# Sixteen cross-attention and expert batches on one core: queries made ahead from a transposed x, deviation applied later

## The chip, the cores and the metric

The kernel runs on one core of a Trainium2 chip. The metric is the device time of one execution in microseconds (us). The engines are TensorE (PE, matrix products and transposes into PSUM), VectorE (DVE), ScalarE (ACT), GpSimd (POOL) and SyncE (SP, which here only issues transfers). Each runs its own stream of instructions in program order; semaphores are the only ties between them. Everything is float32 except the signs, which are bf16.

## What is computed

Sixteen batches of 256 tokens with 256 features; each batch has a context of 77 keys. One layer of cross-attention with 16 heads of 16 columns, sparsemax in place of softmax, then an expert layer in which each token picks two of eight experts, and a shared expert on top.

```python
def sparsemax(x):                       # the reference sorts; the kernel iterates on tau
    ...
    return jnp.clip(x - tau, 0.0)       # tau so that each row sums to 1
qh = _split_heads(layernorm(x) @ Wq + bq)
kh, vh = _split_heads(ctx @ Wk + bk), _split_heads(ctx @ Wv + bv)
attn = sparsemax(einsum('bhqd,bhkd->bhqk', qh, kh) * 16 ** -0.5)
x = x + (attn @ vh) @ Wo + bo
h = layernorm(x)
...                                     # top 2 of 8 by logits + lb_bias, sigmoid weights, normalized
x = x + sum_e w_e * (relu(h @ w1_e) ** 2 @ w2_e) + relu(h @ cfc) ** 2 @ cproj
```

Sparsemax needs, for each row of 77 scores, the tau at which the parts above it sum to 1. The kernel takes a first tau from the eight largest scores, then three rounds of Newton's method and a last step; a verdict on the sums decides whether a loop of spare steps runs.

## The kernel before

A batch is two tiles (t = 0, 1) of 128 tokens. Batches are pipelined over turns. In the turn of batch b, DVE works on the scores of b (the new batch, parity p), ends the rounds of b-1 (mid, parity q), does the norm and routing of b-2 (late) and the expert gates of b-2 and b-3 (old). Each engine's order is written out by hand: `fill()` for the first seven batches, `turn()` for the rest, once per engine.

The path of one batch:
- `new_stats` (DVE, mean and variance of x), `new_rstd` (POOL, L318: 1/deviation and shift), `new_norm` (ACT, L552: normalized x), `new_turned` (PE transposes L1033, ACT copies L582), `new_queries` (PE products L1043, ACT adds bq, L587), `new_scores` (PE L1052, ACT L594 scales by 16^-0.5 and writes S).
- `new_tau` (DVE, L1621: 16 MAX8 for each tile), a guess on POOL, then rounds r = 0 to 2: POOL subtracts tau from S (`subtract`, helper line L346), ACT takes signs (L603), DVE sums the magnitudes (`round_sum`, L1632), adds up the signs (`round_fold` L1646, `round_count` L1652) and steps (`round_step`, L1655 to L1668, the last operation gives tau). `round_lean` (L1641) is a 32-column operation that uses tau. Round 3 has relu on ACT (L612), `last_sum` (L1672) and `last_step` (L1679).
- `mid_subtract` (POOL), `mid_attention` (ACT), `mid_magnitude` (DVE, L1689), `mid_verdict`, `late_verdict` (L1709, reads a count that PE makes in `late_unsettled`) and `late_settle` (the branch, L1717). PE's `late_pieces` (L1091, 20 records of transposes of attn) wait for that branch.
- `late_heads` (PE, L1103), ACT's copy, `late_output` (PE, L1121), `late_residual` (DVE, L1757), `late_stats` (DVE), `late_rstd` (POOL), `late_norm` (ACT), `late_turned`, `late_route`, `late_gate`, `late_weights`, `late_weight_roots` (POOL, L414), `late_roots` (PE transposes the weights, ACT copies them).
- SP's `spread_weights` (L253) stores the transposed weights in DRAM and reads them back on all partitions; the first gate (`old_gates` i = 1, L1799) waits for that. Then nine experts: `layer1` (PE, L1151), gate, square (ACT, L670), `layer2` (PE, L1164), in groups of four records each; `old_finish` (DVE, L1807), `store` (SP, L264).

SP's own order in a turn is `place_values`, `load_x(b + 2)`, `spread_weights(b - 1)`, `store(b - 2)`; each waits for what it needs and holds up those behind it. `load_x` (L248) waits for the normalized x and for `new_residual` (POOL, L336: x plus bo), since both read the buffer that it fills.

POOL's order in a turn is residual, norm of the late batch, round 2, routing, round 3, keys, attn, round 0 of the next batch, deviation, round 1.

## Time and profile before

| | us |
|---|---|
| three runs | 806.54, 810.07, 810.37 |
| median | 810.07 |
| span of the profiled execution | 806.7 |
| PE busy | 748.7 (93%) |
| DVE busy | 629.3 (78%) |
| POOL busy | 524.8 (65%) |
| ACT busy | 464.8 (58%) |

Busy is the time in which at least one instruction of an engine runs. Records of PE overlap, so a group's length is read from its start to the start of the next group. Rows of a timeline give start, duration, engine, line, operation, output and inputs, and how many instructions are merged; in brackets stands the idle time before a row and who ended it. The chain of waits is followed back from the last instruction to what released it, step by step. Code lines are those of the kernel before.

### The profile page before, as it was taken

The page shows a single profiled execution, that of the slowest core. Times are in us where ns is not written, and L with a number is a line of the kernel's source. Part 1 is how long each engine was busy: PE and PEld are TensorE (multiplying, and loading weights), DVE is VectorE, ACT ScalarE, POOL GpSimd, SP SyncE. Part 2 cuts the span into 40 slices and gives each one's busy share as a digit, 9 for nine tenths or more (in the row PEclk, how much of TensorE's full clock was granted, in tenths as well). Part 3 has the DMA queues.
Part 4 walks back from the last instruction along what each step waited for, and adds up shares of the span by engine and source line. Part 5 has one row for each costly group of instructions (what it writes and reads, how often), then busy time and mean ns, then how long its engine had stood idle before and what let it go on. Part 6 is the DMA issues. An engine that isn't in the chain of part 4 may idle for free.

```text
span 806.7 us, 14068 instructions
## 1 busy us (share of the span) xinstructions
PE 748.7 (93%) x4512; PEld 612.7 (76%) x4512; DVE 629.3 (78%) x1827; ACT 464.8 (58%) x778; POOL 524.8 (65%) x585
## 2 busy tenths in 40 slices
PE   5457798899999999999999999999999999999998
PEld 4345676677887878788787878888887878787887
DVE  2877688698979889798979798897989797883221
ACT  3455475566657575666666575766666665655221
POOL 1767676767767767867687677768676777673100
PEclk9888998999999999999999999999999999999999
DMA  9310020101020001201020100201020101101010
GB/s 272 119 21 14 1 61 15 67 14 55 17 56 30 30 37 20 68 27 53 18 71 14 66 15 9 67 28 53 19 70 27 54 16 20 42 14 66 2 66 13
DMA packets 41050, 34.81 MB, mean 43 GB/s; under 512 B 23409, under 2 KB 38926, under 8 KB 38926
## 3 DMA queue, kind: packets, MB, share of 16 engines
q1 hardware_dynamic: 39713, 33.45, 13.7%
q10 hardware_dynamic: 1261, 0.44, 0.3%
q8 instruction: 36, 0.59, 0.3%
q14 instruction: 40, 0.33, 0.1%
HBM read 28.30 MB, written 4.33 MB: 40 GB/s over the span
## 4 chain that ended last, share of the span: by engine, by line
DVE 43%; POOL 23%; issue 16%; PE 14%; ACT 3%; DVEq 1%; DMA 0%; POOLq 0%; ACTq 0%
POOL over L346 15%; DVE fsum L1632 9%; DVE top L1625 7%; PE y_ps L1164 6%; DVE fold_a L1646 5%; PE h_ps L1151 5%; DVE g L1799 3%; POOL roots L414 3%; POOL attn L346 2%; DVE lean L1641 2%; DVE fsum L1672 2%; ACT over L612 2%; DVE fold_b L1652 1%; DVE unsettled L1703 1%; DVE f_stats L1597 1%
## 5 line engine op out<-in xcount | busy, mean ns | idle before, releaser
L346 POOL TENSOR_TENSOR over<-S,tau 128x1232 f32<-128x1232 f32 x128 | 286.8, 2256 | 109.1 <-DVE tau L1668 106.3
L1164 PE MATMUL y_ps<-w_sb,hid 128*128 128x256 f32 x1152 | 284.7, 383 | 3.6 <-ACT hid L670 2.7
L1151 PE MATMUL h_ps<-x1nT,w_sb 128*128 128x256 f32 x1152 | 286.9, 386 | 0.3 <-DVE g L1799 0.3
L1164 PEld LDWEIGHTS y_ps<-w_sb,hid 128*128 128x128 f32 x1152 | 212.8, 191 | 37.9 <-issue 7.7
L1151 PEld LDWEIGHTS h_ps<-x1nT,w_sb 128*128 128x128 f32 x1152 | 214.0, 192 | 30.4 <-issue 2.6
L610 ACT ACTIVATE signs<-over 128x1232 bf16<-128x1232 f32 x96 | 118.2, 1233 | 71.7 <-POOL over L346 71.1
L1799 DVE SCALAR_TENSOR_TENSOR g<-h_ps,sw_all 128x512 f32<-128x512 f32 x128 | 86.5, 684 | 78.9 <-ACT hid L670 44.2
L1632 DVE TENSOR_REDUCE fsum<-over 128x16 f32<-128x1232 f32 x96 | 137.2, 1429 | 13.7 <-POOL over L346 11.2
L670 ACT ACTIVATE hid<-g 128x512 f32<-128x512 f32 x144 | 89.5, 624 | 83.1 <-PE y_ps L1164 56.0
L346 POOL TENSOR_TENSOR attn<-S,tau 128x1232 f32<-128x1232 f32 x32 | 71.4, 2252 | 42.8 <-DVE tau L1679 42.8
L1625 DVE MAX8 top<-S 128x8 f32<-128x77 f32 x512 | 74.5, 221 | 6.7 <-ACT S L600 6.7
L1672 DVE TENSOR_REDUCE fsum<-over 128x16 f32<-128x1232 f32 x32 | 45.8, 1435 | 36.0 <-ACT over L612 36.0
L1646 DVE TENSOR_TENSOR fold_a<-signs 128x640 bf16<-128x640 bf16 x96 | 53.6, 571 | 2.5 <-ACT signs L610 2.5
L625 ACT ACTIVATE attnT<-s_ps 128x512 f32<-128x512 f32 x64 | 37.8, 593 | 30.4 <-PE s_ps L1091 29.6
L1091 PE MATMUL s_ps<-ident,attn 128*128 128x128 f32 x320 | 44.5, 278 | 8.6 <-DVEq L1717 8.1
L1091 PEld LDWEIGHTS s_ps<-ident,attn 128*128 128x128 f32 x320 | 36.3, 139 | 18.3 <-DVEq L1717 14.2
L612 ACT ACTIVATE over<-over 128x1232 f32<-128x1232 f32 x32 | 39.1, 1229 | 10.7 <-POOL over L346 10.7
L617 ACT ACTIVATE attn<-attn 128x1232 f32<-128x1232 f32 x32 | 39.1, 1230 | 5.6 <-POOL attn L346 5.4
L598 ACT ACTIVATE S<-s_ps 128x936 f32<-128x936 f32 x32 | 30.4, 950 | 19.3 <-PE m_ps L1064 19.3
L1658 DVE TENSOR_REDUCE den<-fold_b 128x32 f32<-128x640 bf16 x48 | 39.3, 818 | 1.2
L1103 PE MATMUL m_ps<-attnT,v_block 128*32 128x256 f32 (+1 forms) x544 | 38.4, 384 | 0.1
L414 POOL TENSOR_TENSOR roots<-roots,exponents 128x6 f32<-128x6 f32 x16 | 25.8, 1613 | 13.4 <-DVE roots L1789 13.4
(106 smaller groups left out, 922.8 us busy)
## 6 DMA issues: line engine op xcount, KB each, us to landing
sw_all<-sw_scratch SPq DMA_DIRECT2D x16, 1024.0 KB, 4.7
x_sb<-in_x SPq DMA_DIRECT2D x16, 256.0 KB, 2.8
w_sb<-in_w SPq DMA_DIRECT2D x2, 2048.0 KB, 12.7
out_y<-wk_sb SPq DMA_DIRECT2D x16, 256.0 KB, 2.1
sw_all<-in_ctx SPq DMA_DIRECT2D x1, 1078.0 KB
v_block<-v_all SPq DMA_DIRECT2D x56, 9.6 KB
wk_sb<-in_wk SPq DMA_DIRECT2D x1, 256.0 KB, 4.4
wq_sb<-in_wq SPq DMA_DIRECT2D x1, 256.0 KB, 4.4
```

What stands on the lines that cost most here:

```text
L346: return pool.tensor_tensor(dst, S[:, p, t, :, 0:NK], tau[:, p, t].rearrange("p (h o) -> p h o", o=1).broadcast_to([P, NH, NK]), ALU.subtract)
L610: act.activation(signs[:, p, t, :, 0:NK], over[:, p, t], ACT.Sign).then_inc(sign_done[p].sem, 1)
L612: act.activation(over[:, p, t], over[:, p, t], ACT.Relu).then_inc(relu_done[p].sem, 1)
L670: act.activation(hid[:, i % 2], g[:, i % 2], ACT.Square).then_inc(hid_ready.sem, 1)
L1091: last = pe.transpose(s_ps[0:rows, i, c % 4 * P:(c % 4 + 1) * P], flat[:, c * P:c * P + rows], ident[:])
L1151: last = pe.matmul(h_ps[:, i % 2, c, :], w1_sb[:, e, k, c * P:(c + 1) * P], x1nT[:, p, k, :], start=(k == 0), stop=(k == KC - 1))
L1164: last = pe.matmul(y_ps[:, t, :], hid[:, i % 2, c, t * P:(t + 1) * P], w2_sb[:, e, c, :], start=(i == 0 and t == 0 and c == 0), stop=(i == ...
L1625: last = dve.max(top8[:, t, h], S[:, p, t, h, 0:NK])
L1632: dve.tensor_reduce(fsum[:, p, t * NH:(t + 1) * NH], over[:, p, t], AX.X, ALU.add, apply_absolute_value=True).then_inc(f_summed[p].sem, 1)
L1646: dve.tensor_tensor(fold_a[:, p, t], signs[:, p, t, :, 0:SW // 2], signs[:, p, t, :, SW // 2:], ALU.add).then_inc(signs_folded[p].sem, 1)
L1672: dve.tensor_reduce(fsum[:, p, t * NH:(t + 1) * NH], over[:, p, t], AX.X, ALU.add).then_inc(f_summed[p].sem, 1)
L1799: dve.scalar_tensor_tensor(g[:, i % 2], h_ps[:, i % 2], 0.0, sw_all[:, p, e:e + 1, :].broadcast_to([P, KC, TOK]), ALU.max, ALU.mult).then_ ...
```

## The change

The query product is made from x itself, not from the normalized x. The host gives a second copy of x, transposed (`x_turned`). The columns of Wq are centred once at the start: PE averages them, DVE subtracts the average, so the product of any x with Wq no longer holds x's mean. What is left of the norm is a factor for each token, 1/deviation. It is applied where ACT scales the scores; the bias is multiplied by the deviation and added to the query.

- Batches 0 and 1 ("direct"): PE adds the bias by a product with a diagonal of deviations (`new_diag`), ACT copies.
- Batches 2 to 15 ("raw"): their products are made during the fill, between the pairs' context products. Six batches stay in SBUF (`q_raw`); eight go to DRAM and are read back on SP's queue from batch 8 on, four turns ahead. In the batch's turn DVE adds bias times deviation (`new_queries`, two operations with a pointer scalar). The deviations reach all partitions through DRAM, on ACT's queue (`store_root`, `spread_root`).
- Gone: `new_norm`, `new_turned` on PE and ACT, `new_queries` on PE and ACT.
- The weights' loads on SP are split and mixed with loads of `x_turned` and stores of raw queries.
- The orders of all engines are written anew.

```diff
+DIRECT = 2
+HELD = 6
+RAW = tuple(range(DIRECT + HELD, 16)) + tuple(range(DIRECT, DIRECT + HELD))
+TURNED = 4
...
         @block.sync
             def load_x(b, p):
-                sp.wait_ge(xn_ready.sem, xn_ready.at(b - 2))
+                sp.wait_ge(veps_ready.sem, veps_ready.at(b - 2))
                 sp.wait_ge(xb_ready.sem, xb_ready.at(b - 2))
...
+            def load_turned(j):
...
+                sp.wait_ge(raw_done.sem, raw_done.at(j - TURNED))
+                sp.dma_start(xT_slots[raw_slot(j)], chunked(x_turned[RAW[j]])).then_inc(xT_loaded[raw_slot(j)], 16)
...
                     spread_weights(b - 1, q)
+                if DIRECT + HELD <= b + 4 < NB:
+                    load_raw(b + 4)
                 if old:
                     store(b - 2)
...
+            load_turned(12)
+            load_turned(13)
+            sp.dma_start(w2_sb[:, 4:E], w2[4:].rearrange("e (k p) n -> p e k n", p=P)).then_inc(w_ffn, 16)
             for b in range(NB + 2):
...
         @block.gpsimd
             def turn(b, p, q, ahead, new, mid, late, old, aged):
-                if old:
-                    new_residual(b - 3, q)
+                if late:
+                    new_keys(b - 2)
                 if aged:
                     late_rstd(b - 4)
...
                     subtract(b - 3, q, 3, 0)
                     subtract(b - 3, q, 3, 1)
-                if late:
-                    new_keys(b - 2)
-                if old:
+                    new_residual(b - 3, q)
                     mid_subtract(b - 3, q, 0)
...
         @block.scalar
+            def take_raw(j):
+                home = staged[j] if j < SPILLED else q_raw[:, RAW[j] - DIRECT]
+                act.wait_ge(raw_done.sem, raw_done.at(j))
+                act.activation(home, raw_bank(j).rearrange("p (k n) -> p k n", k=KC), ACT.Copy).then_inc(raw_taken.sem, 1)
...
+            def spread_root(b):
+                act.wait_ge(root_stored.sem, root_stored.at(b - DIRECT))
+                act.wait_ge(q_taken.sem, q_taken.at(b - 1))
+                act.dma_start(root_all[:], root_dram.rearrange("(a p) t -> a (p t)", a=1).broadcast_to([P, TOK])
+                              ).then_inc(root_spread.sem, 16)
...
             def new_scores(b, p, t):
-                               ACT.Copy, scale=DH ** -0.5)
+                               ACT.Copy, scale=ln_rstd[:, p, t:t + 1])
...
         @block.tensor
+            def raw_queries(j, c):
...
+                pe.wait_ge(xT_loaded[raw_slot(j)], raw_loads(j))
+                pe.wait_ge(raw_taken.sem, raw_taken.at(j - (2 if j < TWO_BANKS else 1)))
...
+                for k in range(KC):
+                    last = pe.matmul(raw_bank(j)[:, c * TOK:(c + 1) * TOK], wq_sb[:, k, c * P:(c + 1) * P],
+                                     xT_slots[raw_slot(j)][:, k, :], start=(k == 0), stop=(k == KC - 1))
...
         @block.vector
+            def new_queries(b):
...
+                dve.wait_ge(root_spread.sem, root_spread.at(b - DIRECT))
...
+                for c in range(KC):
+                    dve.scalar_tensor_tensor(qT[:, c].rearrange("a (t p) -> a t p", t=T), roots_by_tile, bq_sb[:, c:c + 1],
+                                             q_raw[:, (b - DIRECT) % HELD, c].rearrange("a (t p) -> a t p", t=T),
+                                             ALU.mult, ALU.add).then_inc(q_taken.sem, 1)
...
             def turn(b, p, q, ahead, new, mid, late, old, aged):
                 if mid:
                     round_count(b - 1, q, 1)
                     round_step(b - 1, q, 1)
+                    round_lean(b - 1, q, 2)
...
                     round_count(b - 1, q, 2)
                     round_step(b - 1, q, 2)
+                if new:
+                    new_queries(b)
                 if old:
                     old_gates(b - 3, q, 7)
                     old_gates(b - 3, q, 8)
@@
                     last_step(b - 1, q)
-                if ahead:
-                    new_stats(b + 1, q)
-                if mid:
                     mid_magnitude(b - 1, q)
                 if new:
                     new_tau(b, p, 0)
                     new_tau(b, p, 1)
                 if late:
                     old_gates(b - 2, p, 1)
+                if ahead:
+                    new_stats(b + 1, q)
+                if old:
+                    old_finish(b - 3, q)
                 if mid:
                     mid_tolerance_sum(b - 1)
+                if late:
+                    old_gates(b - 2, p, 2)
+                if mid:
                     mid_verdict(b - 1)
+                    late_verdict(b - 1)
+                    late_settle(b - 1, q)
                 if new:
                     round_sum(b, p, 0, 0)
-                if mid:
-                    late_verdict(b - 1)
-                    late_settle(b - 1, q)
-                if late:
-                    old_gates(b - 2, p, 2)
...
                     round_step(b, p, 0)
-                if old:
-                    old_finish(b - 3, q)
+                    round_lean(b, p, 1)
                 if late:
                     old_gates(b - 2, p, 3)
-                if new:
-                    round_lean(b, p, 1)
-                    round_sum(b, p, 1, 0)
                 if mid:
                     late_residual(b - 1, q)
                     late_stats(b - 1, q)
                 if new:
+                    round_sum(b, p, 1, 0)
+                    round_sum(b, p, 1, 1)
                     round_fold(b, p, 1, 0)
                     round_fold(b, p, 1, 1)
-                    round_sum(b, p, 1, 1)
```

In DVE's `fill()` of the changed kernel `new_stats(2, 0)` stands between `new_tau(1, 1, 0)` and `last_sum(0, 0, 0)`; before, it stood behind `last_step(0, 0)`. In ACT's turn `store_root(b + 1)` and `spread_root(b + 1)` stand ahead of the signs of round 1, and both evictions of the new scores stand behind both relus. In PE's turn three groups of layer products still stand between the first transposes of attn and the output product, and the scores of the new batch stand behind two groups of `layer2(b - 3, 5)`.

## Rows read from the trace of the kernel before

**Rows 1.** Table by stretches: stretch, length, busy us of each engine, PE clock, DMA, GB/s

```profile
40.00:60.00 20.00, 12.13 (x82) 8.69 (x80) 15.49 (x39) 10.46 (x17) 13.18 (x12) 0.82 0.12 21
...
400.00:500.00 100.00, 98.73 (x601) 81.89 (x601) 87.92 (x253) 62.73 (x104) 72.57 (x79) 1.00 0.12 35
```

**Rows 2.** Chain of waits, one turn: start us, length us, what

```profile
491.86 2.26 POOL over L346
...
501.23 4.47 POOL over L346 x2
...
536.50 2.26 POOL over L346
```

**Rows 3.** Timeline of DVE in the same turn: start us, length us, then the operation

```profile
508.68 0.19 DVE L1679 SCALAR_TENSOR_TENSOR tau<-step,tau 128x32 f32<-128x32 f32 x1
...
516.30 0.68 DVE L1799 SCALAR_TENSOR_TENSOR g<-h_ps,sw_all 128x512 f32<-128x512 f32 x1
...
529.84 0.74 DVE L1757 TENSOR_TENSOR x<-m_ps,xb 128x256 f32<-128x256 f32 x2
...
532.90 1.43 DVE L1632 TENSOR_REDUCE fsum<-over 128x16 f32<-128x1232 f32 x1
534.25 0.48 DVE L1652 TENSOR_TENSOR fold_b<-fold_a 128x640 bf16<-128x640 bf16 x1
```

**Rows 4.** Timeline of PE in the same turn

```profile
502.58 0.38 PE L1040 MATMUL m_ps<-ident,xn 128*128 128x128 f32 x2
502.79 2.76 PE L1164 MATMUL y_ps<-w_sb,hid 128*128 128x256 f32 x12
505.39 1.89 PE L1048 MATMUL m_ps<-xnT,wq_sb 128*128 128x256 f32 x8
507.11 1.03 PE L1151 MATMUL h_ps<-x1nT,w_sb 128*128 128x256 f32 x4
...
520.50 1.09 PE L1091 MATMUL s_ps<-ident,attn 128*128 128x128 f32 x8 [0.51 <-DVEq L1717]
...
527.87 1.89 PE L1121 MATMUL m_ps<-wo_sb,OT 128*128 128x256 f32 x8
529.60 1.03 PE L1151 MATMUL h_ps<-x1nT,w_sb 128*128 128x256 f32 x4
```

**Rows 5.** Timelines of SP and POOL; landing times of the weights' spread

```profile
504.25 0.46 SPq L251 DMA_DIRECT2D x_sb<-in_x  x1
...
507.18 0.35 SPq L260 DMA_DIRECT2D sw_all<-sw_scratch  x1
...
530.61 1.29 POOL L341 TENSOR_TENSOR xb<-x_sb,bo_sb 128x512 f32<-128x512 f32 x1
...
DMA to landing us min/median/max: 4.5/4.7/6.4
```

**Rows 6.** Groups by line: busy us, mean ns; one tile's spread in ns; one POOL subtraction

```profile
L1757 DVE TENSOR_TENSOR x<-m_ps,xb 128x256 f32<-128x256 f32 x32 | 12.0, 415 | 2.7 <-PE m_ps L1121 2.7
...
L1641 DVE SCALAR_TENSOR_TENSOR lean<-tau,S x48: 193/205/2096, 31.4 to 721.7; 128x32 f32<-128x32 f32 x48
...
26.72 2.94 POOL L346 TENSOR_TENSOR over<-S,tau 128x1232 f32<-128x1232 f32 x1
```

**Rows 7.** Fill: DVE's end of batch 0; the load of half the expert weights

```profile
58.22 1.44 DVE L1672 TENSOR_REDUCE fsum<-over 128x16 f32<-128x1232 f32 x1 [4.20 <-ACT over L612]
...
61.85 0.19 DVE L1679 SCALAR_TENSOR_TENSOR tau<-step,tau 128x32 f32<-128x32 f32 x1
...
w_sb<-in_w SPq DMA_DIRECT2D x2, 2048.0 KB, 12.7
```

960 lines of the change are left out of this document (532 added, 428 removed).

## The prediction

> **What bounds the kernel now.** I read the table by stretches first. From 400 to 500 us TensorE (PE) is busy 98.73 us of 100, VectorE (DVE) 87.92, GpSimd (POOL) 72.57 [rows 1]. The easy reading is that PE is full and that whatever leaves PE is won. Then I read the chain of waits. In it one batch's turn repeats: the subtraction that opens sparsemax round 2 starts at 491.86 and again at 536.50 us, so a turn is 44.64 us [rows 2]. Through the steady turns this chain runs mostly over DVE and POOL, with PE only as a visitor. So I read the timelines of DVE and PE inside that turn and looked for a closed loop.
>
> The loop has five legs, and each ends where the next begins:
> - a: round-2 subtraction to round-3 subtraction, 491.86 to 501.23, 9.37 us [rows 2].
> - b: two POOL subtractions, ACT's relu, two DVE sums and the last step of the threshold tau, ending at 508.68 + 0.19 = 508.87: 7.64 us [rows 2, 3].
> - c: on DVE, in program order, from there to the end of the verdict branch; PE's transposes of attn start at 520.50 and wait for just that: 11.63 us [rows 3, 4].
> - d: on PE, transposes, heads and output product, 520.50 to 529.60, and the addition of the residual at 529.84: 9.34 us [rows 3, 4].
> - e: on DVE, residual, statistics, two folds, one sum, count and step, 529.84 to the next round-2 subtraction at 536.50: 6.66 us [rows 2, 3].
>
> They add up to 44.64, the whole turn, and nothing in them is slack. PE's own work is nearly as long: a product of four records follows the next after 0.86 us (529.60 against 527.87 is 1.73 for eight) [rows 4], and PE stands idle only 0.51 us where the transposes wait [rows 4]. So there are two bounds a hair apart: PE's load, and a loop of DVE, POOL and PE in which PE's share is only leg d.
>
> The Trainium skill, "Perfetto Trace Analysis", section "Identifying the Most-Contended Engine", calls matmul busy time a poor measure of how full PE is and asks for the weight loads' busy share instead. Here that share is 81.89 against 98.73 [rows 1]. By matmul busy time the change would give the full gain of the first rival below; by the page's measure PE has room and another engine may decide. The loop that closes on 44.64 without PE's load agrees with the page.
>
> **The change, part by part.**
>
> *Out of each turn.* PE loses two pairs of transposes, 502.79 - 502.58 = 0.21 us each, and the query products, 507.11 - 505.39 = 1.72 [rows 4]: 2.15 us a turn. None of this lies in legs a to e: PE's share, leg d, keeps its 20 transposes of attn, its heads, its output product and, by the new order, three groups of layer products in between, as before. ACT loses three small steps; ACT is not in the loop except for relu. Leg d: 0.
>
> *Into each turn: new_queries on DVE,* two operations of 128x256 directly behind the step that releases the round-3 subtraction. The nearest row is line 1757, 415 ns each with one operand in PSUM [rows 6]. The new ones read two operands from SBUF while POOL wants to read SBUF too. Such an operation of only 32 columns takes 193 ns at least and 2096 at most (line 1641), and a POOL subtraction beside a DVE fold took 2.94 us [rows 6] where two together take 4.47 in the chain [rows 2]. So they keep each other waiting. The bounds for leg b are 0 (POOL goes first) and 0.8 (both DVE operations first); I take one operation, +0.4, because POOL's pow and spreading, which now end a little earlier, still cover the first in part. If the second waits a whole subtraction, gates 7 and 8 follow about 2.2 us later; that is covered, since DVE otherwise waits for relu there.
>
> The Trainium skill, "SBUF — State Buffer", section "SBUF: two separate sides", says that a DVE operation with two SBUF inputs and a GpSimd operation that reads SBUF exclude each other for a whole instruction. The 2096 ns agree. Without such a lock leg b would gain nothing from it, and the sum would be 13 x 0.4 = 5 us lower.
>
> *The order of DVE in leg c.* Out: the sum of 1.35 us (534.25 - 532.90 [rows 3]) that covered PE's count of unsettled rows; the magnitude, which now stands directly behind the last step and meets no POOL work (about 0.65, an estimate from the spread of line 1641 [rows 6]); smaller waits and one scalar operation, about 0.35. In: old_finish, two operations of about 0.34 (as the pair at 529.84 with 0.74 [rows 3]); one more gate, 0.6 (as the 0.68 at 516.30 without its end [rows 3]); PE's count, now uncovered, about 0.4. Leg c: -2.35 + 1.7 = -0.65.
>
> *The order of DVE in leg e.* Before, the round-1 sum of the first tile ran ahead of the residual, while PE finished its output product. Now gate 3, residual and statistics come first and both sums stand behind them. DVE then idles until the output product arrives, and the sum, 1.35 us, is paid after it; 0.33 comes back, since the residual's first tile no longer waits for the second. Leg e: +1.0. This is the term that I trust most: the order is written out, and the output product hangs on leg d.
>
> *The residual on POOL.* new_residual moves from behind round 1 to behind the round-3 subtraction. POOL is idle there, so its 1.29 us [rows 5] cost nothing on POOL. But SP's queue loads the next x only when it is done, and the storing and spreading of the expert weights are queued behind that load. The subtractions end 4.47 us into leg b plus 0.4, the residual 1.3 later: 15.6 us into the turn. From the load's issue to the spread's issue SP took 507.18 - 504.25 = 2.93, and the spread lands 4.5 to 6.4 us later, median 4.7 [rows 5]: at 23.3. The first gate, which waits for it, stood at 516.30, that is 24.4 into the turn [rows 3]; in the new order it could start at 22.6 (508.87 is 17.0 into the turn, + 0.4, + 5.1 for the maxima). Wait: 0.7, of which a part is swallowed by the verdict's own wait for POOL. Behind it on DVE stand statistics, finish and verdict, all in leg c, and PE's transposes wait for them. Bounds 0 to 0.6, and 2.3 more if a spread takes 6.4; I take 0.15 to 0.2, as the verdict's wait is at hand in any case.
>
> *DMAs per turn.* The deviations go to DRAM and back on ACT's queue; ACT waits for the store (at most the 2.93 us that SP's queue took from load to spread [rows 5]) ahead of a sign. The sign is needed only behind the two sums of leg e, 4 us later: 0. From batch 8 on SP loads 256 KB of spilled queries ahead of the output's store; nobody waits for that store soon: 0.
>
> Sum of a turn: 0 + 0.4 - 0.65 + 0 + 1.0 + 0.15 = **+0.9 us**. Thirteen turns (batches 3 to 15) run in the loop: +11.7.
>
> *The fill.* PE gets 14 x 1.72 = 24 us of products of raw x. From 40 to 60 us it is busy 12.13 of 20 and ACT 10.46 [rows 1], so they fit, but not for nothing: products, ACT's evictions and the key and value pairs now form one queue up to batch 1's scores, and relu of batch 0's last round stands behind those on ACT. Before, the first last sum of batch 0 started at 58.22 after 4.20 us of waiting for relu [rows 7]; PE's queue from batch 0's scores at about 17.5 us holds ten raw batches (17.2 us), four pairs' keys and values (about 11), batch 1's own queries (2.6), scores and contexts (about 5): 36 us, so the last scores at 54, ACT's copies of them at 56 and relu's end at 57 to 58, as before within 1 us. New is that the statistics of batch 2 stand ahead of this sum on DVE and wait for a load of x that SP issues only behind the last raw loads and 1 MB of w2. 2 MB take 12.7 us to land [rows 7]; half of it and the loads around it put x at 59 to 60, the statistics end near 61, and the last step, before at 61.85 [rows 7], comes at 64. Fill: +2, bounds -1 and +6. The start itself (means and centring in place of normalizing and turning) is worth 0 within 1. Tail: the same PE work in nearly the same order, 0 within 2.
>
> **The sum.** The profiled execution's span is 806.7 us; the three runs are 806.54 to 810.37, median 810.07, so it is at their lower end. 806.7 + 11.7 + 2 = 820.4. I forecast **820**.
>
> **Rivals.**
> - *PE was the bound.* Then a turn loses 2.15, 13 x 2.15 = 28: 806.7 - 28 + 2 = 781. For it: 98.73 of 100. Against it: the loop closes without PE's load, and the new order lengthens leg e. Chance 0.10.
> - *The loop gets shorter.* The waits of DVE for POOL that the new order avoids (line 1641 went to 2096 ns [rows 6]) free more of DVE than I count, and the output product arrives 1 to 2 us sooner because PE has room. A turn of 43.8 to 44.4 gives 13 x -0.2 to -0.8: 798 to 806. This is the mechanism on the other side; it decides once the residual can start before 35 us into the turn, where DVE is free. Chance 0.13.
> - *Off the loop, and no order matters:* turns as before, the fill +2: 809. Chance 0.17.
> - *The weights' spread comes late in every turn,* at 6.4 instead of 4.7: +1.5 more a turn, 840; or the fill costs +6 and more: 825 to 832. Chance 0.10 beyond 831.
>
> **How the numbers follow.** The forecast's own case, 814 to 831, has 0.50 and with the slow rival 0.60. Range: 793 to 831, which leaves out 0.10 below and 0.10 above; the forecast's own range is 812 to 831. This kernel's measurement tells about 0.5%, some 4 us, from no change: faster 0.23, same 0.17, slower 0.60.
>
> **What would show it.** Right: turns of about 45.5 us between equal points; PE's busy time falling below 97% in the turns and its idle time standing before the attn transposes and the scores; residual on DVE waiting for PE; a first gate that waits for the weights' spread; batch 0's last step near 64. Wrong: turns of 42.5 with PE still without gaps (first rival); a residual that starts as soon as DVE is free (second); or a stretched fill, in which a load of x or a raw load holds DVE or PE for long.

## The result and the profile after

The changed kernel takes **851.72 us** (median of six runs, 844.67 to 853.02); the kernel before took 807.93 in six runs beside them. The ratio is 1.0518, interval 1.0484 to 1.0552: slower by 5.2%, where 820 had been forecast (1.2% over the 810.07 of the three runs known then). The profiled execution has a span of 842.9 us against 806.7. It is the fastest of the six, so the rows below explain 36.2 us of a difference of 44 between the medians; what the longer runs add is taken up with the run of the light products.

The last step of tau closes a batch's sparsemax, so its rows cut the run into stretches. The timeline of DVE, after (start us, length us, engine, line of the changed kernel, operation, output and inputs, how many; in brackets the idle time before it and who ended it), for batches 0, 2, 6 and 15:

```profile
64.29 0.19 DVE L1824 SCALAR_TENSOR_TENSOR tau<-step,tau 128x32 f32<-128x32 f32 x1
...
155.89 0.19 DVE L1824 SCALAR_TENSOR_TENSOR tau<-step,tau 128x32 f32<-128x32 f32 x1
...
355.92 0.19 DVE L1824 SCALAR_TENSOR_TENSOR tau<-step,tau 128x32 f32<-128x32 f32 x1
...
768.36 0.19 DVE L1824 SCALAR_TENSOR_TENSOR tau<-step,tau 128x32 f32<-128x32 f32 x1
```

The same rows of the kernel before, for batches 2, 6 and 15 (batch 0's is in [rows 7]):

```profile
150.64 0.19 DVE L1679 SCALAR_TENSOR_TENSOR tau<-step,tau 128x32 f32<-128x32 f32 x1
...
330.10 0.19 DVE L1679 SCALAR_TENSOR_TENSOR tau<-step,tau 128x32 f32<-128x32 f32 x1
...
731.89 0.19 DVE L1679 SCALAR_TENSOR_TENSOR tau<-step,tau 128x32 f32<-128x32 f32 x1
```

| stretch | before | after | difference | forecast |
|---|---|---|---|---|
| start to batch 0's last step | 61.85 | 64.29 | +2.4 | +2 |
| to batch 2's (two turns) | 88.79 | 91.60 | +2.8 | 0 |
| to batch 6's (four turns) | 179.46 | 200.03 | **+20.6** | 4 x 0.9 = +3.6 |
| to batch 15's (nine turns) | 401.79 | 412.44 | +10.65 | 9 x 0.9 = +8.1 |
| to the end | 74.81 | 74.54 | -0.3 | 0 |

Rows give the starts of the last steps; their ends, 0.19 us later, are used from here on. Of the 22.5 us between 842.9 and the forecast 820.4, 17 lie in the four turns of batches 2 to 6. Those are turns whose orders are written out by hand in `fill()`. Only from batch 7 on does the kernel run the regular `turn()`, which is the one that I had read and priced.

**The regular turn.** The table by stretches, after (stretch, length, busy us of PE, its weight loads, DVE, ACT, POOL, granted clock, DMA share, GB/s), answers [rows 1]:

```profile
40.00:60.00 20.00, 18.84 (x125) 15.10 (x123) 15.20 (x40) 13.19 (x21) 12.77 (x11) 1.00 0.82 271
...
400.00:500.00 100.00, 92.23 (x566) 74.48 (x566) 85.52 (x264) 56.73 (x90) 71.04 (x78) 1.00 0.22 58
```

PE falls from 98.73 to 92.23, and nothing is won by it. POOL's timeline, after, for the turn that answers [rows 2]:

```profile
431.06 4.49 POOL L429 TENSOR_TENSOR over<-S,tau 128x1232 f32<-128x1232 f32 x2 [4.73 <-DVE tau L1813]
...
437.51 1.52 POOL L499 TENSOR_TENSOR roots<-roots,exponents 128x6 f32<-128x6 f32 x1 [0.51 <-DVE roots L1934]
...
440.13 4.83 POOL L429 TENSOR_TENSOR over<-S,tau 128x1232 f32<-128x1232 f32 x2
444.93 1.30 POOL L424 TENSOR_TENSOR xb<-x_sb,bo_sb 128x512 f32<-128x512 f32 x1
```

DVE's timeline, after, from batch 7's last step to batch 8's, answers [rows 3]:

```profile
401.64 0.19 DVE L1824 SCALAR_TENSOR_TENSOR tau<-step,tau 128x32 f32<-128x32 f32 x1
...
408.06 0.69 DVE L1944 SCALAR_TENSOR_TENSOR g<-h_ps,sw_all 128x512 f32<-128x512 f32 x1 [0.87 <-DMA sw_all<-sw_scratch]
...
412.47 0.15 DVE L1854 CAST unsettled_count<-s_ps 1x1 int32<-1x1 f32 x1 [0.72 <-PE s_ps L1184]
...
422.49 0.42 DVE L1902 TENSOR_TENSOR x<-m_ps,xb 128x256 f32<-128x256 f32 x1 [1.69 <-PE m_ps L1230]
423.25 0.42 DVE L1902 TENSOR_TENSOR x<-m_ps,xb 128x256 f32<-128x256 f32 x1 [0.34 <-PE m_ps L1230]
...
425.19 2.77 DVE L1777 TENSOR_REDUCE fsum<-over 128x16 f32<-128x1232 f32 x2
...
439.98 2.87 DVE L1731 SCALAR_TENSOR_TENSOR qT<-root_all,bq_sb,q_raw 128x256 f32<-128x256 f32 x2
...
447.96 0.19 DVE L1824 SCALAR_TENSOR_TENSOR tau<-step,tau 128x32 f32<-128x32 f32 x1
```

PE's timeline, after, the transposes of attn that begin leg d, answers [rows 4]:

```profile
413.98 1.31 PE L1198 MATMUL s_ps<-ident,attn 128*128 128x128 f32 x10 [0.48 <-DVEq L1862]
```

The legs of this turn, cut as in the prediction: c 413.98 - 401.83 = 12.15; d to the residual's start, 422.49, 8.51; e to the next round-2 subtraction at 431.06, 8.57; a to 440.13, 9.07; b to 448.15, 8.02. Sum 46.32, against 44.64. Four of the nine regular turns are quiet, 45.72 to 45.76, with c between 11.55 and 11.59 and the other legs as here; the last is 44.89. SP's timeline, after, shows the spread for which the first gate waits ([rows 5]); the gate starts at 408.06, 5.25 after the spread's issue:

```profile
399.97 0.38 SPq L282 DMA_DIRECT2D x_sb<-in_x  x1
...
402.81 0.34 SPq L311 DMA_DIRECT2D sw_all<-sw_scratch  x1
```

This spread is issued 1.0 us behind the last step (401.83). In the kernel before it was issued 1.7 us ahead of that step (507.18 against 508.87, [rows 3, 5]), and up to 5.4 ahead in other turns: it had landed long before the gate asked for it, even where it took 6.4 us. In the changed kernel, landing times, all spreads (min, median, max):

```profile
DMA to landing us min/median/max: 4.6/4.8/7.2
```

The median is as before, but now nothing covers a slow one. No gate of the kernel before, or of any kernel below with its orders, waits for the spread; with the new orders one to eight gates of a run do.

The group of the added queries, after (busy us, mean ns, idle before), where [rows 6] had only far neighbours:

```profile
L1731 DVE SCALAR_TENSOR_TENSOR qT<-root_all,bq_sb,q_raw 128x256 f32<-128x256 f32 x28 | 43.1, 1580 | 2.7 <-issue 1.4
```

**The fill and the written-out turns.** DVE's timeline, after: the statistics of batch 2 ahead of batch 0's last sum (answers [rows 7]), then one wait in each of the turns 2 to 3, 4 to 5 and 5 to 6:

```profile
59.77 0.43 DVE L1748 BATCH_NORM_STATS2 ln_stats<-x_sb 128x6 f32<-128x256 f32 x1 [4.52 <-DMA x_sb<-in_x]
...
162.81 0.76 DVE L1952 TENSOR_TENSOR wk_sb<-y_ps,x 128x256 f32<-128x256 f32 x2 [3.94 <-PE y_ps L1273]
...
268.88 0.69 DVE L1944 SCALAR_TENSOR_TENSOR g<-h_ps,sw_all 128x512 f32<-128x512 f32 x1 [3.67 <-DMA sw_all<-sw_scratch]
...
315.54 0.69 DVE L1944 SCALAR_TENSOR_TENSOR g<-h_ps,sw_all 128x512 f32<-128x512 f32 x1 [4.22 <-DMA sw_all<-sw_scratch]
```

ACT's timeline, after, the copies of the transposed weights from which those last two waits come:

```profile
261.00 0.36 ACT L747 ACTIVATE swT<-m_ps 8x256 f32<-8x256 f32 x1
...
305.63 0.36 ACT L747 ACTIVATE swT<-m_ps 8x256 f32<-8x256 f32 x1
```

In the regular turn the weights leave SP at 402.81, 1.0 us after the last step. In turn 4 to 5 ACT copies them at 261.00, which is 7.1 after the last step at 253.94, behind the scores of the next batch and two pieces of attention, and SP spreads at 262.72; in turn 5 to 6 the copy stands level with the last step (305.80), and SP spreads at 308.37. The late issue is only part of the two waits: these are also the two slowest spreads of the run, landed 6.1 and 7.15 us after their issue. At the median of 4.8 the gates would have started about 1.3 and 2.4 us sooner (estimates from these rows). In turn 5 to 6 the verdict stands behind the waiting gate on DVE, and PE's transposes of attn behind the verdict; in turn 4 to 5, where the verdict is already done, the rest of round 0 stands behind it. In turn 2 to 3 it is `old_finish` between the two halves of `new_tau` that waits for PE's last expert; the second half starts only at 164.87, 8.8 us after the last step. Before, these turns ran at 44.63 to 45.53; after, 50.50, 47.36, 51.86 and 50.31.

### The profile page after: what moved, and what is told of

It is laid out like the page before. It is cut to its first block and busy times, and to the rows that moved or that the text cites. A ratio compares the mean times of both kernels' runs of the same rounds, so it can differ in the third digit from the quotient of the medians.

```text
span 842.9 us, 14003 instructions
## 1 busy us (share of the span) xinstructions
PE 755.2 (90%) x4468; PEld 608.9 (72%) x4468; DVE 644.6 (76%) x1829; ACT 437.9 (52%) x700; POOL 526.8 (63%) x586
## 5 line engine op out<-in xcount | busy, mean ns | idle before, releaser
L429 POOL TENSOR_TENSOR over<-S,tau 128x1232 f32<-128x1232 f32 x128 | 291.4, 2291 | 143.2 <-DVE tau L1813 138.9
L1260 PE MATMUL h_ps<-x1nT,w_sb 128*128 128x256 f32 x1152 | 290.9, 392 | 23.7 <-DVE g L1944 21.9
L1260 PEld LDWEIGHTS h_ps<-x1nT,w_sb 128*128 128x128 f32 x1152 | 218.6, 195 | 64.8 <-DVE g L1944 26.8
L1791 DVE TENSOR_TENSOR fold_a<-signs 128x640 bf16<-128x640 bf16 x96 | 47.8, 508 | 3.2 <-ACT signs L698 2.3
L715 ACT ACTIVATE attnT<-s_ps 128x512 f32<-128x512 f32 x64 | 35.2, 597 | 26.5 <-PE s_ps L1198 26.4
L1731 DVE SCALAR_TENSOR_TENSOR qT<-root_all,bq_sb,q_raw 128x256 f32<-128x256 f32 x28 | 43.1, 1580 | 2.7 <-issue 1.4
L686 ACT ACTIVATE S<-s_ps,ln_rstd 128x936 f32<-128x936 f32 x32 | 33.1, 1033 | 20.1 <-issue 13.8
L1171 PE MATMUL s_ps<-k_diag,qT 32*128 32x156 f32 x384 | 25.8, 316 | 16.2 <-DVE qT L1731 12.0
```

Source lines behind the costliest of these rows:

```text
L429: return pool.tensor_tensor(dst, S[:, p, t, :, 0:NK], tau[:, p, t].rearrange("p (h o) -> p h o", o=1).broadcast_to([P, NH, NK]), ALU.subtract)
L1260: last = pe.matmul(h_ps[:, i % 2, c, :], w1_sb[:, e, k, c * P:(c + 1) * P], x1nT[:, p, k, :], start=(k == 0), stop=(k == KC - 1))
L1731: dve.scalar_tensor_tensor(qT[:, c].rearrange("a (t p) -> a t p", t=T), roots_by_tile, bq_sb[:, c:c + 1], q_raw[:, (b - DIRECT) % HELD, c] ...
L1791: dve.tensor_tensor(fold_a[:, p, t], signs[:, p, t, :, 0:SW // 2], signs[:, p, t, :, SW // 2:], ALU.add).then_inc(signs_folded[p].sem, 1)
```

## The experiments

**First question: the written-out turns.** Theory A: their orders cost the 20 us, by late waits. Rival: those turns lose because PE still catches up with the raw products. The first kernel moves only the weights' chain of batches 2 to 4 forward, on DVE, POOL, PE and ACT.

```diff
 vector:  round_sum(3, 1, 2, 1)
+         late_weights(2)
          round_fold(3, 1, 2, 1)
          ...
-         late_weights(2)
 gpsimd:
+         late_weight_roots(2)
          subtract(3, 1, 3, 0)
 scalar:
+         late_roots(2)
          sign_or_relu(3, 1, 3, 0)
```

> The changed kernel, with the weights' chain of batches 2 to 4 alone put back to where the steady turn has it (VectorE's sums of roots and GpSimd's powers for batch 2 ahead of round 3, TensorE's transposes of the weights of batches 2 and 3 ahead of the next scores, ScalarE's copy of the turned weights for batches 2, 3, 4 ahead of the last subtraction's relu). Theory A, the written-out orders: in the turns from batch 4 to 5 and from 5 to 6 VectorE's first gate waited 3.7 and 4.2 us for the weights' spread, with round 0 queued behind it; both waits go, the legs from last step to round 1 fall from 19.7 and 22.5 to about 17.6 us, and the span falls by 5 to 8 us from 842.9, to 835 to 838 us. Rival B, the added work of the first turns (the product for 14 batches, its stores and loads): the turned weights come early but the spread is as late as before, or another wait takes its place; within 2 us of 842.9.

Measured: 845.13, ratio 1.0485 [1.0444, 1.0527], span 841.0. Turn 5 to 6 fell from 50.31 to 44.68, so that wait and what hung on it were its whole loss (its spread, issued 1.0 after the last step, also landed in 4.2 us in place of 7.15). But 2 to 3, 3 to 4 and 4 to 5 took 52.49, 48.59 and 50.76: other waits stood right behind, as rival B has it, and the span moved by 1.9 us only. Theory A holds for one turn.

The second kernel uses the regular turn from batch 4 on and leaves the written-out orders of later turns away, on all engines.

```diff
-        def turns(turn):
-            for b in range(7, NB + 4):
+        def turns(turn, first=4):
+            for b in range(first, NB + 4):
...
```

> The changed kernel, with the steady turn's order on every engine from turn 4 on (the written-out orders of the turns after it are dropped; the transfer of batch 4's deviations is issued one place earlier). Theory A, the written-out orders: the turns from batch 3 on, measured last step to last step at 47.4, 51.9 and 50.3 us, all become 45.7 to 46.3 us: 11 to 13 us less, span 830 to 832 us. Rival B, the added work in the first turns: these turns stay at 47 to 50 us, span 838 to 843 us.

Measured: 835.38, ratio 1.0337 [1.0310, 1.0363], span 833.5. Turns 3 to 4, 4 to 5 and 5 to 6 are 46.28, 46.04 and 46.48; 2 to 3, still by hand, is 50.38. Theory A holds for these turns: the same work in the regular order costs 46. Between the ratios, 1.0518 and 1.0337, lie some 15 us.

The third begins at batch 3.

> The changed kernel, with the steady turn's order on every engine from turn 3 on (turn 4 on brought the span from 842.9 to 833.5 us). In the turn from batch 2 to 3 (50.4 us there) TensorE waited 3.3 to 3.8 us for VectorE's queries of batch 3, which the written-out order has behind a sum and a gate, and VectorE then 3.9 to 5.4 us for the end of TensorE's products, with half of the next batch's first guess queued behind that wait. Theory A, the order: this turn falls to about 46.2 us as well, span 828 to 830 us. Rival B, TensorE is still behind with the added products of the first turns: the turn stays at 49 us or above, span 832 to 835 us.

Measured: 836.01 (831.41 to 840.19), ratio 1.0370 [1.0331, 1.0410], span 829.6. Turn 2 to 3 falls to 45.73, as theory A says, and turn 1 to 2 rises from 47.78 in the run above to 49.50: part of the gain is given back one turn earlier. From batch 2 to 6 the four turns now take 183.9, 4.4 more than before in place of 20.6. The profiled run is the fastest of the four; by the medians this kernel is no faster than the one above, and its runs spread as widely as the changed kernel's.

**Second question: the terms of the regular turn.** If leg e's +1.0 comes from the late sums, putting them back must return it.

```diff
                     mid_verdict(b - 1)
+                if new:
+                    round_sum(b, p, 0, 0)
+                if mid:
                     late_verdict(b - 1)
                     late_settle(b - 1, q)
                 if new:
-                    round_sum(b, p, 0, 0)
...
                     old_gates(b - 2, p, 3)
+                if new:
+                    round_sum(b, p, 1, 0)
                 if mid:
                     late_residual(b - 1, q)
                     late_stats(b - 1, q)
                 if new:
-                    round_sum(b, p, 1, 0)
-                    round_sum(b, p, 1, 1)
                     round_fold(b, p, 1, 0)
                     round_fold(b, p, 1, 1)
+                    round_sum(b, p, 1, 1)
```

> The changed kernel, with VectorE's order of the steady turn put back for two sums: round 0's first ahead of the verdict's cast, round 1's first ahead of the residual. Theory C, the sums: the leg from last step to round 1 goes back from 17.6 (up to 18.2) to 17.3 us and the leg from round 1 to round 2 from 11.04 to 10.3 us: 1.0 to 1.3 us in each of the turns from batch 7 on, 8 to 11 us in all, span 832 to 835 us. Rival D, the product of TensorE or the queries on VectorE are what lengthens the turn: legs stay within 0.2 us, span 841 to 843 us.

Measured: 846.57, ratio 1.0486 [1.0443, 1.0528], span 845.1. From round 1 to round 2 the turn takes 10.33 to 10.76 in place of 11.04 (before: 10.30), as expected, and the turns still last 45.6 to 46.2, because the way from the last step to round 1 grew from 17.6 to 18.2; the span that theory C gave did not come. The timeline of DVE of this kernel shows who ends it:

```profile
649.60 0.49 DVE L1791 TENSOR_TENSOR fold_a<-signs 128x640 bf16<-128x640 bf16 x1 [0.74 <-ACT signs L698]
```

ACT's sign of the second tile stands behind a piece's copies that wait for PE's transposes. While DVE's sums were late nobody waited for it. The next kernel moves that sign forward as well (with the regular turn from batch 4).

```diff
                     late_pieces(b - 1, 0, 0)
-                    late_pieces(b - 1, 0, 1)
-                    late_pieces(b - 1, 0, 2)
                 if new:
                     sign_or_relu(b, p, 0, 1)
+                    late_pieces(b - 1, 0, 1)
+                    late_pieces(b - 1, 0, 2)
```

> As the kernel with the steady turn from turn 4 on (span 833.5 us), and in the steady turn the two sums back in their old places as in the run before, and ScalarE's sign of round 0's second half behind the first piece of the transposed attention instead of behind the third. With the two sums alone the leg from round 1 to 2 fell from 11.04 to 10.3 us, but the leg from last step to round 1 rose from 17.6 to 18.2 us, with VectorE's fold waiting 0.74 us for that sign. Theory C: the three orders together are the steady turn's loss but for the queries: 17.3 and 10.3 us, the turn 44.8 us, in 12 turns 14 to 19 us less: span 815 to 820 us. Rival: the sign waits for the verdict all the same and the turn stays at 45.6 us: span 829 to 833 us.

Measured: 840.40, ratio 1.0410 [1.0377, 1.0443], span 839.5. The way to round 1 is 17.36 in the quiet turns, but from round 1 to round 2 it is now 11.55 to 12.1, and the turn is longer than either expectation. The waits of this kernel between 400 and 500 us (engine, what, for whom: us in total, times, longest):

```profile
ACT signs L681 <- DMA root_scratch<-ln_root: 6.2, 2, 3.2
```

This is the deviations' store, priced at 0 "since the sign is needed only behind the two sums of leg e". True, but only as long as those sums stand late: the two terms are not independent.

The kernel after that takes the mends together: regular from batch 3, sums and sign as above, the store behind that sign, and batch 2's statistics behind batch 0's last step.

```diff
                     sign_or_relu(b, p, 0, 1)
+                if ahead:
+                    store_root(b + 1, q)
...
                 new_tau(1, 1, 0)
-                new_stats(2, 0)
                 last_sum(0, 0, 0)
                 last_sum(0, 0, 1)
                 last_step(0, 0)
+                new_stats(2, 0)
```

> The changed kernel with all of its orders that the runs have named put right: the steady turn from turn 3 on (span 829.6 us with that alone), the two sums and the sign of round 0 back in their places, the store of the deviations issued behind that sign instead of right ahead of its own broadcast, and batch 2's statistics behind batch 0's last step. In the run with the sums and the sign back the leg from round 1 to 2 was 11.5 to 12.1 us and ScalarE's sign of round 1 waited 3.1 us for that store's landing in two of two turns looked at. Theory: that wait goes, the leg is 10.3 us and the turn 44.8 us, 13 turns with 1.0 to 1.2 us less; batch 0's last step at 62.3 us instead of 63.7: span 813 to 817 us, still slower than the kernel before. Rival: ScalarE's signs wait for the broadcast's issue or for the transposed attention, the turn stays above 45.5 us: span 824 to 830 us.

Measured: 830.77, ratio 1.0267 [1.0224, 1.0310], span 829.2. Batch 0's last step comes at 60.9, so those statistics were the fill's +2.4. But the gain is gone two turns later: batch 2's last step comes at 158.3, against 158.2 with the regular order alone. The turn is 45.57, not back at before's: the verdict comes at c = 12.1. One turn of 49.45 had a first gate that waited 1.87 us for a spread that took 6.3 to land; the verdict's small operations then fell beside a subtraction of GpSimd, and one of 128x2 elements took 2.21 us.

**The queries on DVE (leg b).** Here the queries get their bias in 8 of 256 columns only.

> The changed kernel, leaving out most of what it computes for the queries of batches 2 to 15: VectorE multiplies and adds 8 of 256 columns, so its output is not the reference's. Theory: VectorE's two operations hold up GpSimd's subtraction of round 3 (4.83 us where it takes 4.46) and nothing else: the leg from round 3 to last step falls from 8.01 to 7.64 us, 5 us less in all, span 836 to 839 us. Rival: they are what fills VectorE, and the turn falls by their whole 2.9 to 3.2 us, span 800 to 810 us. If the leg stays at 8.01 us, it isn't the queries: 842 to 843 us.

Measured, in a single run: 842.77, span 840.9. Leg b falls from 8.02 to 7.64 in every regular turn, which is before's 7.64. The added operations cost 0.38 a turn, forecast 0.4.

**PE as the bound.** In the kernel before, half of the queries' inner sum from batch 2 on, about 0.86 us of PE's work a turn.

```diff
-                for k in range(KC):
+                for k in range(KC if b < 2 else 1):
...
```

> The kernel before, leaving out half of the queries' product on TensorE from batch 2 on (half of the inner sum, 0.86 us a turn), so its output is not the reference's. Loop theory: TensorE doesn't set the turn; it stays at 44.64 us, span 805 to 807 us. Rival, TensorE was the bound: 0.86 us less in each of 14 turns, span 794 to 796 us.

Measured, in a single run: 810.76, span 808.9; the turn is 44.62 against 44.64. PE was not the bound of the turn. (The span is longer by the start: batch 0's last step ended at 64.72 in place of 62.04.)

**Leg a.** It fell by 0.3 where I had forecast 0. The rows of POOL and DVE in the kernel before say why: POOL's last small step on the weights ended at 501.27 (a record's end lies a few hundredths inside the next one), and the round-3 subtraction follows at 501.23 [rows 2], though tau stood at 500.81.

```profile
501.05 0.22 POOL L425 TENSOR_TENSOR sw<-spread 128x16 f32<-128x16 f32 x1
```

```profile
500.62 0.19 DVE L1668 TENSOR_TENSOR tau<-tau,step 128x32 f32<-128x32 f32 x1
```

So the weights were late, not the threshold. The change moves `round_lean` ahead, and the weights start earlier. That alone, in the kernel before, without any of the change's content (the same edit stands in the fill's turns of batches 3 to 5):

```diff
                     round_step(b - 1, q, 1)
+                    round_lean(b - 1, q, 2)
...
                     round_sum(b - 1, q, 2, 1)
-                    round_fold(b - 1, q, 2, 1)
                 if late:
                     late_weights(b - 2)
                 if mid:
-                    round_lean(b - 1, q, 2)
+                    round_fold(b - 1, q, 2, 1)
```

> The kernel before, with the one thing that came out shorter in the changed kernel: VectorE's sums of the roots ahead of the second fold of round 2, and the lean of round 2 right behind the step of round 1. If the leg from round 2 to round 3 fell from 9.37 to 9.08 us because GpSimd's powers for the weights then end ahead of the step (and not because of the queries' leaving), the leg is 9.1 us here too, in 13 turns: 3 to 4 us less than the kernel before, span 803 us. If the queries' leaving did it, the leg stays at 9.37 us and the time at 806 to 808 us.

Measured: **803.56**, ratio 0.9947 [0.9927, 0.9967], span 800.8; leg a is 9.08 and the turn 44.33. Thirteen turns of 0.31 make 4.0 us, about what the ratio says. This is the fastest kernel of the study. POOL's timeline there, weights and subtraction:

```profile
452.19 0.22 POOL L425 TENSOR_TENSOR sw<-spread 128x16 f32<-128x16 f32 x1
452.55 4.46 POOL L346 TENSOR_TENSOR over<-S,tau 128x1232 f32<-128x1232 f32 x2
```

Now the weights end at 452.41 and tau, at 452.47, is the last.

A second step in the same manner cost time instead: the first fold ahead of the second gate, which seemed to wait 1.07 us for PE, and the lean ahead of the second sum.

```diff
                     late_settle(b - 1, q)
+                if new:
+                    round_fold(b, p, 0, 0)
                 if late:
                     old_gates(b - 2, p, 2)
                 if new:
-                    round_fold(b, p, 0, 0)
+                    round_lean(b, p, 0)
                     round_sum(b, p, 0, 1)
                     round_fold(b, p, 0, 1)
                     round_count(b, p, 0)
-                    round_lean(b, p, 0)
```

> The kernel before with the order of the leg from round 2 to 3 as in the run that gave 0.9947 (turn 44.33 us), and in the leg from last step to round 1 VectorE's second gate behind the first fold of round 0 and the lean ahead of the second sum. Both sat between GpSimd's second subtraction of round 0 and the step: the fold took 1.03 us beside GpSimd and let the second sum start 0.26 us late, the lean 0.12 us. Loop theory: the leg falls from 17.33 to 17.0 us, the turn to 44.0 us, 13 turns: 4 us less than with the first leg alone, span 796 to 798 us. If the second sum then waits for something else, 800 to 801 us.

Measured: 818.83, ratio 1.0101 [1.0078, 1.0124], span 818.0; the turn is 45.43. DVE's and POOL's timelines of this kernel:

```profile
435.91 0.15 DVE L1709 CAST unsettled_count<-s_ps 1x1 int32<-1x1 f32 x1
437.06 1.59 DVE L1646 TENSOR_TENSOR fold_a<-signs 128x640 bf16<-128x640 bf16 x1 [1.00 <-DVE unsettled_count L1709]
```

```profile
436.05 2.25 POOL L346 TENSOR_TENSOR over<-S,tau 128x1232 f32<-128x1232 f32 x1
```

Two misreadings. The 1.00 us before the fold is what the branch takes, not a wait for PE, so it stays whatever stands behind it. And the fold, which at this size takes 0.48 [rows 3], takes 1.59 here: it ends at 438.65, and POOL's subtraction ends at 438.30. The gate had filled most of that time: one of its inputs is in PSUM, and beside the same subtraction in the kernel with leg a alone it took 0.69. The Trainium skill, "SBUF — State Buffer", section "SBUF: two separate sides", says that the side that starts second is blocked for the whole instruction of the other; 438.30 + 0.48 = 438.78 agrees with the row to 0.13. This is 0.7 of the turn's 1.1 us; the other 0.4 lies between round 1 and round 2 (10.68 in place of 10.30), where the residual's second half now waits 0.28 us for PE's output product.

**Content or orders?** The last kernel on the regular turn keeps the content of the change (raw products, deviations by DRAM, queries on DVE) and takes before's regular orders on the four engines, with the leg-a edit, from batch 3 on; the store stands behind the sign and the deviations' spread behind the heads.

```diff
                     last_step(b - 1, q)
+                if ahead:
+                    new_stats(b + 1, q)
...
-                if ahead:
-                    new_stats(b + 1, q)
-                if old:
-                    old_finish(b - 3, q)
...
                     round_step(b, p, 0)
+                if old:
+                    old_finish(b - 3, q)
```

> What the change computes with, from turn 3 on, the steady orders of the kernel before on all four engines (in the version that gave 0.9947), with the queries of a turn on VectorE behind the step of round 2, the deviations' store behind ScalarE's sign of round 0's second half and their broadcast behind the heads; in the first turns batch 2's statistics behind batch 0's last step, and TensorE's second half of batch 2's scores right behind the first half. Loop theory: the content costs the turn only GpSimd's wait beside the queries (0.37 us, leg 8.0 us); the other legs are 9.08, 17.3 and 10.3 us, the turn 44.7 us in 13 turns; batch 0's last step at 61 us, the turn from batch 1 to 2 at 46 to 47 us: span 806 to 811 us, about the kernel before. Rival, the content itself makes verdict, transposed attention and residual late: the turn stays at 45.5 us, span 817 to 822 us.

Measured: 817.32, ratio 1.0121 [1.0083, 1.0158], span 815.3. All regular turns but the last are 44.75 to 44.78: 0.43 above the 44.33 of the same orders without the content, of which leg b's 0.37 is most. POOL's timeline of this kernel, two subtractions of one turn:

```profile
409.13 4.50 POOL L429 TENSOR_TENSOR over<-S,tau 128x1232 f32<-128x1232 f32 x2 [3.08 <-DVE tau L1440]
...
418.21 4.83 POOL L429 TENSOR_TENSOR over<-S,tau 128x1232 f32<-128x1232 f32 x2
```

So the content costs 0.4 us a regular turn, and the other 1.0 us of the changed kernel's quiet turn (45.73) is its order. Against the kernel before, 815.3 - 806.7 = 8.6 us are left, of which 6.8 are there at batch 2's last step (157.65 against 150.83). But this kernel has the gain of leg a in it. Against the same orders without the content (span 800.8) it is 14.5: 8.5 at batch 2's last step (149.16 there), 4.4 in the twelve turns up to batch 14's and 1.6 behind it.

**The first turns.** The raw products add work to PE there. With 16 of 256 columns of them in twelve of fourteen batches:

> The changed kernel, leaving out most of TensorE's products of the turned x in the first turns: for 12 of the 14 batches 16 of 256 columns are computed (some 20 us less on TensorE ahead of 110 us), so its output is not the reference's. Theory B for the first turns, the added products: batch 0's last step comes at 62 instead of 64.3 us, batch 1's at 105 instead of 109.3 us and batch 2's at 151 instead of 156 us; span 834 to 838 us. Rival: these are late for other reasons (the late load of x for batch 2, orders on VectorE and GpSimd): within 1.5 us of the changed kernel's, span 840 to 843 us.

Measured, in a single run: 853.31, span 851.5. The last steps of batches 0 to 2 end at 63.70, 108.01 and 155.75, against 64.48, 109.53 and 156.08. The products are not the loss. The run is longer than the changed kernel's profiled one by later turns (4 to 5 took 54.26, 6 to 7 took 50.78), in which first gates waited 4.9 and 2.7 us for spreads that landed 7.35 and 7.0 us after their issue; the second stands in a regular turn. That the changed kernel's own longer runs, up to 853.02, are longer by slow landings too is likely, but there is no profile of one.

Three kernels then move single steps of the first turns, each on top of the one with the old orders. The first moves three places on DVE (`new_stats(3)` behind the step, `old_gates(0, 3)` behind the second `new_tau(2)`, the residual behind the sum).

> The version with the old steady orders (span 815.3 us), and in the first turns three places on VectorE: batch 3's statistics behind batch 1's step of round 2 instead of inside that round, batch 0's third gate behind the second first guess of batch 2 instead of ahead of it, and batch 2's first sum of round 1 ahead of batch 1's residual. In that version batch 2's last step came at 157.65 us, in the kernel before at 150.83: leg a of batch 1 13.93 against 12.43, last step to round 1 18.97 against 17.34, round 1 to 2 11.01 against 10.30 us. Theory, the orders also here: the three legs fall by 1.5, 1.0 and 0.7 us, batch 2's last step comes at 154 to 155 us, the span falls to 811 to 813 us. Rival, the content (queries and products beside the first turns) holds VectorE and TensorE whatever the order: batch 2's last step within 1 us of 157.65, span 814 to 817 us.

Measured: 818.22, ratio 1.0130 [1.0101, 1.0160]. Batch 1's last step comes at 108.0 (109.0 without the edit), but by a start that was 1.0 sooner (batch 0's at 61.3 in place of 62.3), ahead of the edits: turn 0 to 1 is 46.75 in both. And turn 1 to 2 is 50.10 (48.61), and batch 2's last step at 158.1, as the rival had it: DVE had the verdict's sums ready at 117.77 and waited 3.25 us for PE's count.

The second moves that count four groups forward in PE's order.

> The version with the old steady orders (span 815.3 us), and on TensorE the count of batch 1's unsettled rows three products of the layers earlier, right behind the first layer's fourth expert. There VectorE's verdict stood at 119.5 us, and the transposed attention began at 122.3; in the kernel before at 116.55, 11.3 us behind the last step against 13.2. Theory, TensorE's queue: between 100 and 110 us it is busy 6.7 us of 10 (8.9 in the kernel before) as its scores wait for the queries, and the layers that it then has ahead of the count make verdict and round 0's sums late; the turn from batch 1 to 2 falls from 48.6 by 1 to 2 us, span 813 to 814.5 us. Rival, VectorE itself: its verdict stands behind two first guesses and a third gate that waits 2.4 us, so that the count can come no sooner than 119.6; the turn stays within 0.5 us of 48.6, span 815 to 816.5 us.

Measured: 819.78, ratio 1.0134 [1.0101, 1.0167]. Batch 2's last step ends at 159.05, later still: a gate that stands ahead of the verdict on DVE still waits 2.42 us for PE, so the verdict's sums are ready only at 118.39, and PE, which now has the count in front of its next products, stands 2.5 us for them.

The third has both, and ACT's second sign ahead of the first piece.

> The version with the old steady orders (span 815.3 us) with both of the last two changes to the first turns at once, and ScalarE's sign of batch 2's round 0, second half, ahead of the first piece of the transposed attention. With VectorE's order alone its verdict came at 117.7 us but waited 3.25 us for TensorE's count; with the count early alone VectorE's verdict came late by a gate, and its fold then waited 2.4 us for that sign. Theory, three covers one behind another: together GpSimd's second subtraction of round 0 sets the leg from last step to round 1, which falls from 19.0 to 17.7 us or less (20.4 and 21.0 in the two runs); the turn from batch 1 to 2 is 46.5 to 47.5 us, batch 2's last step at 154.5 to 156 us, span 812 to 814 us. Rival, the added work itself: another wait takes their place and batch 2's last step stays at 157 us or later, span 815 to 817 us.

Measured: 817.40, ratio 1.0096 [1.0065, 1.0127], span 815.1. Turn 1 to 2 is 48.81: the way to round 1 falls to 17.82, the way from there to round 2 rises from 11.01 to 12.13. Batch 2's last step ends at 156.30, 1.35 sooner, but 1.26 of that are there at batch 0's last step, ahead of the edits: the two turns together are as long as without them.

So each wait that was taken away showed the next one. Two of these waits have a cause that the expectations did not name, TensorE's clock. In the kernel with the old orders and in the first two of the three, the granted clock was 0.50 to 0.59 from 110 to 115 us, where PE was busy 4.3 to 5.0 of the five, and twelve records of its layer products took 3.65 to 4.44 us in place of 2.75. The table by stretches and PE's timeline of the first of the three:

```profile
110.00:115.00 5.00, 4.27 (x10) 2.83 (x9) 4.93 (x32) 4.31 (x8) 4.50 (x8) 0.50 0.09 10
...
113.29 4.44 PE L1088 MATMUL h_ps<-x1nT,w_sb 128*128 128x256 f32 x12
```

PE's timeline of the third, where the clock was 1.00 from 110 to 120 us:

```profile
113.76 2.75 PE L1088 MATMUL h_ps<-x1nT,w_sb 128*128 128x256 f32 x12
...
117.95 2.86 PE L1101 MATMUL y_ps<-w_sb,hid 128*128 128x256 f32 x12
120.64 1.89 PE L1088 MATMUL h_ps<-x1nT,w_sb 128*128 128x256 f32 x8
122.37 2.65 PE L1026 MATMUL s_ps<-ident,attn 128*128 128x128 f32 x20
```

With the slow rows at the length of the fast ones the first kernel's count would come about 2.6 us sooner (an estimate from these rows and the product of four ahead of them, 2.07 against 1.13), most of the 3.25 that DVE waited. In the third kernel neither the gate nor the count is waited for; there the transposes of attn stand behind twenty records of layer products, and begin at 122.37, though DVE's next operation behind the verdict's branch starts at 119.22. In the kernel before four records stand between count and transposes. No run moves them.

What the first turns lose, 5.5 us in this last kernel against before, is partly open: batch 0's last step is 1.0 sooner, turn 0 to 1 is 3.3 longer and turn 1 to 2 is 3.2 longer. Of the edits only that of batch 3's statistics lies in turn 0 to 1, and it left that turn at 46.75; which order would mend it was not found.

## Why the prediction was right in sign and wrong in size

**The step that failed: "Thirteen turns (batches 3 to 15) run in the loop: +11.7."** The steady turn's price was put on four turns whose orders are written out separately. I compared `turn()` with `turn()`, line by line, and `fill()` only up to batch 0's last step. The four turns cost 20.6, not 3.6, and running them in the regular order brought them to about 46 each, 4.4 over before in all, and the span from 842.9 to 833.5 (first turn at 4) and 829.6 (at 3). Some 3.7 us of the 20.6 are two slow landings of the spread on top of its late issue; they cost time because the new orders had taken away what covered them. The diff showed that "the orders of all engines are written anew"; each of those orders had to be asked which DMA its first gate waits for, and what stands ahead of it.

**The term that was mis-sized in the loop: leg c, -0.65.** It came out at -0.07 in the quiet turns and +0.5 in the turn shown. In a quiet turn two waits stood in DVE's new order, 0.60 of the first gate for PE's layer product, which the sum did not have, and 0.69 for the count, which I had put at 0.4. Together they are 0.9 more than forecast, so the rest of leg c came out 0.3 better. DVE's timeline, after, in such a turn:

```profile
592.00 0.69 DVE L1944 SCALAR_TENSOR_TENSOR g<-h_ps,sw_all 128x512 f32<-128x512 f32 x1 [0.60 <-PE h_ps L1260]
...
596.40 0.15 DVE L1854 CAST unsettled_count<-s_ps 1x1 int32<-1x1 f32 x1 [0.69 <-PE s_ps L1184]
```

The wait for the spread, forecast at 0.15 to 0.2 a turn, stands visibly in one of the nine regular turns of this run: 0.87 in the turn shown, 0.27 more than the gate waits for PE anyway. The other 0.3 of that turn is the branch behind the count, 1.32 in place of 1.00. The mechanism that the prediction named, the residual on POOL and SP's order behind it, is there in nearly every turn, as the spread's issue shows; its price depends on landings, as the kernel with the mends (1.87) and the light products (2.7) show in regular turns.

**The terms that held.** Leg b: +0.38, forecast +0.4; taken away with the operations. Legs d and e together: 17.08 against 16.00, +1.08, forecast +1.0, though not as they were divided: d is 0.83 shorter (forecast 0), since the residual no longer stands behind a sum, and e 1.91 longer. DVE waits 1.69 and 0.34 for the output product and then pays both sums, as told. The fill: batch 0's last step at 64.29, forecast 64, by the statistics that wait 4.52 us for x; moved away, 60.9. Leg a: forecast 0, measured -0.3, by an edit that I had not priced. Sum of a quiet turn: -0.30 + 0.38 - 0.07 + 1.08 = +1.09; forecast +0.9. Nine turns gave +10.65.

**The term that was right for a reason that doesn't last:** the deviations' store at 0. Once the sums stood early it was on the path.

**What was left at nothing:** the two turns behind batch 0, +2.8, never priced.

**The rivals.** PE as the bound: refuted; a half less of the query product moved the turn by 0.02, and PE at 92 of 100 won nothing. PE's idle time stands before the transposes of attn (5.7 us in the whole run) and before the scores (12.0 for DVE's queries), as named, but more before the layer products, which wait for late gates (22). A shorter loop: its half-truth is leg a's 0.3, which needs nothing of the change. Off the loop: no, the turns got longer. The spread that comes late: right in its mechanism, wrong in its place. I had put it at +1.5 in every turn, by a slow landing; it came in two written-out turns at about 4 us, about half by a late issue and half by a landing of 6.1 and 7.15 us. And the last line's "a stretched fill" was the nearest that the text came to the true cause, without a price.

## What to carry to other kernels

Where orders are written out by hand for a fill and for a steady turn, price each written-out turn on its own: find for each DMA that an instruction waits for what stands ahead of its source in that turn's order, on every engine on the way. Ask also how long ahead of its use a transfer lands: the kernel before had a lead that hid landings of 6.4 us, and an order that uses up such a lead turns the spread of landing times into time. A term at zero because it is "needed only later" is zero only beside the term that makes it late; write the two as one. And ask of the step that opens a leg whether its engine was free: the one gain found here, 0.3 us a turn, lay in a GpSimd that had not finished its small steps when the threshold was there.
